# Graph attention start-up: x transposed as it lands and f corrected afterwards, the maximum and the first f1 row by products, h0 added to x behind the scaled rows

### What is the reference?

```python
xn = _layernorm(x)                       # N = 4096 rows, F = 128
feat_1 = xn @ a[:F];  feat_2 = xn @ a[F:]
e = leaky_relu(feat_1 + feat_2.T, 0.2)
U = softmax(where(adj > 0, e, NEG_INF), axis=1)
prop_u = U @ xn;  rowsum = sum(U * 0.5 * U, axis=1)
feat = threshold(coe[2] * (prop_u - xn * rowsum) + (1 - coe[2]) * (xn + prop_u - xn * rowsum))
pu = U @ feat
feat_odd2 = feat - coe[3] * pu
feat_even2 = pu + feat_odd2 * rowsum
feat_odd2 = coe[0] * feat_odd2 + (1 - coe[0]) * h0
x = x + coe[1] * feat_even2 + (1 - coe[1]) * feat_odd2      # coe = sigmoid(temp)
```

### What was edited?

TensorE transposes x itself as its parts land. f is the product of the raw rows with a, and VectorE subtracts mean times the column sums of a (a product with a matrix of ones) and multiplies by rstd. The maximum over partitions is a product of the broadcast column with the identity and a reduction along the row; the f1 row of group 0 is spread over the partitions in the same way, instead of through DRAM. The loads of a and temp go ahead of x. GpSimd adds h0 to x behind the scaled rows of the first pass, and x is stored ahead of load 16; up to there, the loads of adj use two buffers. Two edges instead of four are made ahead of f, and chunks 2 and 4 make one more each. In chunk 0 the comparison and masks come ahead of the row splits. The square root of the statistics goes behind the third copy of transposed x, and the scaling of h0 behind all eight.

```diff
@@ -963,6 +962,7 @@
     TURNS = (85, 101)
+    SPARED = 16
     W = (P + 2, P)
@@ -984,6 +984,8 @@
         f1t = num[0:NT, 0, 0:P]
+        ones = acc[:, 0, 0:P]
+        asum = sb("asum", [P, 2])
         temp = sb("temp", [P, 5])
@@ -1026,7 +1028,8 @@
         s_f1, s_f1T, s_f1s, s_f1d = sem("f1_ready"), sem("f1_transposed"), sem("f1_rows_copied"), sem("f1_in_dram")
-        s_fmax, s_fall, s_z = sem("f2_max_of_partitions"), sem("f2_max"), sem("exponents_ready")
+        s_fmax, s_fall, s_z = sem("f2_max_of_partitions"), sem("f2_maxima_spread"), sem("exponents_ready")
+        s_ones, s_asum, s_f1b = sem("all_ones_ready"), sem("a_summed"), sem("f1_of_group_0_spread")
         s_exp = sem("exponentials_ready")
@@ -1082,7 +1085,7 @@
         LOADS = [n for n in range(NB * NQ) if is_streamed(n)]
-        slot = [i % 4 if 8 <= i < NG * NQ - 4 else i % 2 for i in range(len(LOADS))]
+        slot = [i % 4 if SPARED <= i < NG * NQ - 4 else i % 2 for i in range(len(LOADS))]
         used = [[j for j in range(i) if slot[j] == slot[i]] for i in range(len(LOADS))]
@@ -1099,11 +1102,11 @@
             def _(sp):
+                sp.dma_start(a2[:, :], io["L0_gnn_a"]).then_inc(s_par, 16)
+                sp.dma_start(temp[:, :], io["L0_gnn_temp"].partition_broadcast(P)).then_inc(s_par, 16)
                 for i in range(NG // 2):
...
                     sp.dma_start(x[:, part, :], io["x"][:, part, :]).then_inc(s_x[i], 16)
-                sp.dma_start(a2[:, :], io["L0_gnn_a"]).then_inc(s_par, 16)
-                sp.dma_start(temp[:, :], io["L0_gnn_temp"].partition_broadcast(P)).then_inc(s_par, 16)
                 sp.dma_start(h0, io["L0_gnn_h0"]).then_inc(s_h0, 16)
@@ -1127,13 +1130,13 @@
                 sp.wait_ge(s_f1d, 16)
-                f1_group(0)
                 f1_group(1)
-                sp.wait_ge(s_res, NG)
-                sp.dma_start(x_kept, x[:, :, :]).then_inc(s_saved, 16)
                 for i in range(EARLY + 2, NG * NQ):
...
                         f1_group(i // NQ + 1)
+                    if i == SPARED:
+                        sp.wait_ge(s_res, NG)
+                        sp.dma_start(x_kept, x[:, :, :]).then_inc(s_saved, 16)
                     load(i)
@@ -1179,14 +1182,11 @@
 
+                nc.gpsimd.memset(ones, 1.0).then_inc(s_ones, 1)
+                pool.wait_ge(s_w, 1)
                 pool.wait_ge(s_xn, NG)
+                pool.wait_ge(s_xnT, NG)
                 pool.wait_ge(s_h0s, 1)
-                for g in range(NG):
-                    nc.gpsimd.tensor_tensor(tiles(x, g), tiles(x, g), h0[:, g * TPG:(g + 1) * TPG, :], ALU.add).then_inc(s_res, 1)
-                pool.wait_ge(s_fmax, 1)
-                nc.gpsimd.partition_all_reduce(fall[:, :], fmax[:, :], P, RMAX).then_inc(s_fall, 1)
-
-                pool.wait_ge(s_w, 1)
 
@@ -1198,9 +1198,12 @@
 
-                for k in range(2):
-                    for g in range(NG):
-                        scaled_rows(k, g)
+                for g in range(NG):
+                    scaled_rows(0, g)
+                for g in range(NG):
+                    nc.gpsimd.tensor_tensor(tiles(x, g), tiles(x, g), h0[:, g * TPG:(g + 1) * TPG, :], ALU.add).then_inc(s_res, 1)
+                for g in range(NG):
+                    scaled_rows(1, g)
 
@@ -1214,15 +1217,18 @@
                 nc.scalar.activation(coe[:, :], temp[:, :], ACT.Exp, scale=-1.0).then_inc(s_exp, 1)
-                core.rstd_scalar(1)
-                act.wait_ge(s_h0, 16)
-                act.wait_ge(s_cf, 1)
-                nc.scalar.activation(h0, h0, ACT.Copy, scale=cf[:, 1:2]).then_inc(s_h0s, 1)
                 for g in range(NG):
...
                     nc.scalar.copy(xnt[g % 2], flat[g % TPG].rearrange("p (t f) -> p t f", f=P)).then_inc(s_xnc, 1)
+                    if g == 2:
+                        core.rstd_scalar(1)
+                act.wait_ge(s_h0, 16)
+                act.wait_ge(s_cf, 1)
+                nc.scalar.activation(h0, h0, ACT.Copy, scale=cf[:, 1:2]).then_inc(s_h0s, 1)
+                act.wait_ge(s_f1b, 1)
+                A.tick(nc.scalar.copy(f1g[:, 0, :], flat[2]))
                 act.wait_ge(s_z, 1)
@@ -1243,8 +1249,10 @@
                         act.wait_ge(s_m1, n - 1)
-                    if q == 0:
-                        act.wait_ge(s_f1g[kg % 2], (kg // 2 + 1) * 16)
+                    if n == 0:
+                        A.wait()
+                    elif q == 0:
+                        act.wait_ge(s_f1g[kg % 2], (kg // 2 + kg % 2) * 16)
                     for i in range(CJ):
@@ -1263,7 +1271,7 @@
                     kg, q = n // NQ, n % NQ
-                    if kg == 0:
+                    if kg == 0 and q:
                         hi_rows(0, q)
@@ -1291,6 +1299,8 @@
                     compare(n)
+                    if n == 0:
+                        hi_rows(0, 0)
                     if 1 <= kg <= HG and q == NQ - 1:
@@ -1314,11 +1324,11 @@
                 def transpose_group(g):
-                    pe.wait_ge(s_xn, g + 1)
+                    pe.wait_ge(s_x[g // 2], 16)
                     if g >= TPG:
...
                     for k in range(TPG):
-                        mm = nc.tensor.transpose(flat[g % TPG][:, k * P:(k + 1) * P], xf[:, g * TPG + k, :], core.id32[:, :])
+                        mm = nc.tensor.transpose(flat[g % TPG][:, k * P:(k + 1) * P], x[:, g * TPG + k, :], core.id32[:, :])
                     mm.then_inc(s_xnT, 1)
@@ -1330,7 +1340,16 @@
                     mm.then_inc(s_fs, 1)
+                    if g == 0:
+                        pe.wait_ge(s_ones, 1)
+                        nc.tensor.matmul(flat[TPG + 1][:, 0:2], ones, a2[:, :], start=True, stop=True).then_inc(s_asum, 1)
                 pe.wait_ge(s_f1, 1)
+                for t in range(TPG):
+                    mm = nc.tensor.matmul(flat[2][:, t * P:(t + 1) * P], f1[:, t:t + 1].to_broadcast([P, P]), core.id32[:, :],
+                                          start=True, stop=True)
+                mm.then_inc(s_f1b, 1)
+                pe.wait_ge(s_fmax, 1)
+                nc.tensor.matmul(flat[3][:, 0:P], fmax[:, :].to_broadcast([P, P]), core.id32[:, :], start=True, stop=True).then_inc(s_fall, 1)
                 nc.tensor.transpose(flat[0][0:NT, 0:P], f1[:, :], core.id32[:, :]).then_inc(s_f1T, 1)
@@ -1412,20 +1431,27 @@
 
+                dve.wait_ge(s_asum, 1)
+                V.link(nc.vector.tensor_copy(asum[:, :], flat[TPG + 1][:, 0:2]))
                 done = 0
-                while done < EARLY:
+                while done < 2:
                     edge(done)
...
                 fb = flat[TPG][:, 0:2 * NT].rearrange("p (t c) -> p t c", c=2)
-                V.tick(nc.vector.tensor_copy(f1[:, :], fb[:, :, 0]))
-                V.link(nc.vector.tensor_copy(f2[:, :], fb[:, :, 1]))
+                for k, f in ((1, f2), (0, f1)):
+                    V.link(nc.vector.scalar_tensor_tensor(out=z[:, :], in0=core.mean[:, :], scalar=asum[:, k:k + 1], in1=fb[:, :, k],
+                                                          op0=ALU.mult, op1=ALU.subtract))
+                    V.link(nc.vector.scalar_tensor_tensor(out=f[:, :], in0=z[:, :], scalar=-1.0, in1=core.rstd[:, :],
+                                                          op0=ALU.mult, op1=ALU.mult))
+                    if k:
+                        nc.vector.tensor_reduce(fmax[:, :], f2[:, :], AX, ALU.max).then_inc(s_fmax, 1)
                 dve.sem_inc(s_f1, 1)
-                nc.vector.tensor_reduce(fmax[:, :], f2[:, :], AX, ALU.max).then_inc(s_fmax, 1)
                 V.tick(nc.vector.tensor_scalar(steep[:, :], f2[:, :], STEEP, None, ALU.mult))
+                dve.wait_ge(s_fall, 1)
+                V.link(nc.vector.tensor_reduce(fall[:, :], flat[3][:, 0:P], AX, ALU.max))
                 dve.wait_ge(s_f1T, 1)
                 nc.vector.tensor_copy(f1t, flat[0][0:NT, 0:P]).then_inc(s_f1s, 1)
-                dve.wait_ge(s_fall, 1)
                 V.tick(nc.vector.tensor_scalar(nfall[:, 0:1], fall[:, :], -1.0, None, ALU.mult))
@@ -1566,7 +1592,12 @@
                         done += 1
+                    if n in (2, 4):
+                        edge(done)
+                        done += 1
                     mask2(n)
+                    if n == 0:
+                        lo_rows(0, 0)
                     if 1 <= kg <= NG:
...
                             sums(kg - 1)

```

More of the change, by code:

```diff
@@ L28 @@
 AX = mybir.AxisListType.X
-RMAX = bass.bass_isa.ReduceOp.max
 P = 128
@@ L953, in attention_and_experts @@
 def attention_and_experts(core, io, f1_row, x_kept, x_rows, y_tok):
-    nc, x, V, G, sem = core.nc, core.x, core.V, core.G, core.sem
+    nc, x, V, A, G, sem = core.nc, core.x, core.V, core.A, core.G, core.sem
     RING = 4
```

### Where does the old version spend its time?

How to read it: one execution, slowest core, us unless ns; L and a number is a source line. 1 busy time by engine, 2 the same in 40 slices (tenths; PEclk the granted TensorE clock), 3 DMA queues, 4 the chain that set the end, 5 groups by cost and what they waited for, 6 DMA issues and landing times. The chain is left out here.

```text
span 1220.3 us, 39283 instructions
## 1 busy us (share of the span) xinstructions
PE 1047.4 (86%) x15577; PEld 986.5 (81%) x15577; DVE 965.0 (79%) x2080; ACT 750.4 (61%) x1403; POOL 390.3 (32%) x415
## 2 busy tenths in 40 slices
PE   4289999999999999891799953989989865899996
PEld 4289999999999999891588842889989864788885
DVE  6499989998778997885678848666878675788887
ACT  3376676877786889451466636755665533566653
POOL 2451111110100007066766640000063626666610
PEclk9999999999999999995899985989999996899998
DMA  7479747786147615555332206569889822332141
GB/s 267 169 280 352 276 186 286 280 323 235 46 161 263 227 46 167 198 198 183 97 115 77 78 20 212 197 240 384 326 343 333 338 87 79 113 82 81 53 157 53
DMA packets 61453, 232.16 MB, mean 190 GB/s; under 512 B 11744, under 2 KB 24208, under 8 KB 40412
## 3 DMA queue, kind: packets, MB, share of 16 engines
q1 hardware_dynamic: 52188, 212.72, 48.1%
q0 software_dynamic: 9088, 16.94, 4.1%
HBM read 206.09 MB, written 25.35 MB: 190 GB/s over the span
## 5 line engine op out<-in xcount | busy, mean ns | idle before, releaser
L1366 PE MATMUL banks<-rowops,bytes 128*128 128x130 f16 (+1 forms) x8192 | 474.9, 220 | 33.2 <-DVE bytes L1477 33.2
L1366 PEld LDWEIGHTS banks<-rowops,bytes 128*128 128x128 fp8e4 x8192 | 472.5, 97 | 34.7 <-issue 27.3
L1250 ACT ACTIVATE pos<-f1g,col_steep 128x512 fp8e4<-128x512 f32 x512 | 321.2, 712 | 52.6 <-DVE bytes L1471 51.1
L2049 PE MATMUL banksb<-row_bytes,ah 128*128 128x129 f16 x1536 | 145.3, 226 | 9.8 <-DVE al L1907 9.7
L2049 PE MATMUL banksb<-row_bytes,al 128*128 128x129 f16 x768 | 140.8, 223 | 0.0
L763 ACT ACTIVATE ah<-banksb,b1b 128x256 f32<-128x256 f32 x220 | 92.1, 470 | 70.6 <-PE banksb L863 70.6
L2049 PEld LDWEIGHTS banksb<-row_bytes,ah 128*128 128x128 f16 x1536 | 123.8, 100 | 12.0 <-DVE al L1907 11.1
L1199 POOL TENSOR_TENSOR vd<-wide,col_wd 128x512 f32<-128x512 f32 x16 | 20.8, 1301 | 232.7 <-DVE wide L1525 186.2
L879 PE MATMUL banksb<-weights,row_bytes 128*128 (+1 forms) x880 | 94.5, 223 | 0.0
L487 POOL DMA_INDIRECT y_tok<-rowops,adj x78 | 80.4, 1030 | 43.1 <-ACT rowops L776 28.3
L763 ACT ACTIVATE rowops<-banks,b1a 128x256 f32<-128x256 f32 x156 | 65.2, 470 | 46.6 <-PE banks L863 46.6
(11 more groups left out here) (385 smaller groups left out, 1963.9 us busy)
## 6 DMA issues: line engine op xcount, KB each, us to landing
adj<-in_adj SPq DMA_DIRECT2D x70, 1024.0 KB, 5.4
x<-in_adj SPq DMA_DIRECT2D x26, 1024.0 KB, 6.8
wide<-in_adj SPq DMA_DIRECT2D x26, 1024.0 KB, 5.9
bytes<-in_adj SPq DMA_DIRECT2D x26, 1024.0 KB, 5.5
more_columns<-in_adj SPq DMA_DIRECT2D x12, 1024.0 KB
adj<-x_rows SPq DMA_DIRECT2D x39, 130.0 KB, 2.2
row_bytes<-x_rows SPq DMA_DIRECT2D x39, 130.0 KB, 2.2
wfb<-in_L_ffn_W SPq DMA_DIRECT2D x18, 256.0 KB, 6.3
```

What stands on the lines that cost most here:

```text
L1250: ins = nc.scalar.activation(pos[:, n % 2, i, :], f1g[:, kg % 2, :], ACT.Sigmoid, bias=steep[:, jt:jt + 1], scale=STEEP, saturate=False)
L1366: mm = nc.tensor.matmul(sums_of(kg, t, o), m[:, n % RING, j, t * P:(t + 1) * P], operand(k, q, j, o, h), start=first, stop=last, skip_grou ...
L2049: mm = nc.tensor.matmul(sums[g % 2][t], a[:, n % RING, j, t * P:(t + 1) * P], ry[:, q * CJ + j, h, :], start=False, stop=(q == NQ - 1 and ...
```

### How fast was the old version?

| | |
|---|---|
| median of 3 runs | 1221.12 us (1218.52 to 1221.86) |
| profiled execution | 1222.07 us, span 1220.3 us |
| TensorE busy in the span | 1047.4 us (86%), granted clock 0.943 |
| VectorE, ScalarE, GpSimd busy | 965.0, 750.4, 390.3 us |
| 0 to 16 us: TensorE, VectorE busy | 0.00, 10.05 us |
| 16 to 38 us | 20.35, 14.04 us |
| 38 to 60 us | 0.59, 8.76 us |
| 60 to 96 us | 30.66, 36.00 us |
| 96 to 130 us, 130 to 180 us: TensorE busy | 34.00 of 34, 50.00 of 50 us |
| 180 to 240, 240 to 300, 300 to 330, 330 to 400, 400 to 500 us | busy throughout |

### What was predicted before the run?

TensorE's unbroken mask products were taken to bound the streaming stage, with the start-up chain the limit before it. 12 us early at chunk 5, less about 4 and 1 us, was put at net 7.5 us: 1213.5 us, range 1208.5 to 1219.

### What happened to the run time?

The kernel now needs 0.76% more time.

The changed kernel takes 1232.4 us (median of 7 runs, 1225.40 to 1234.94) against 1221.99 us of the kernel before in the same session (7 runs, 1218.52 to 1226.45): ratio 1.0076, 95% interval 1.0050 to 1.0101. It is slower, where faster was forecast. The profiled execution took 1234.64 us, with a span of 1232.9 us.

The account below looks back on a forecast made before the run.

Parts of the forecast that it names:

- The gain at the start: Start-up chain: normalisation leaves it, f columns about 9 us earlier at 28.5 us, first mask 19 us earlier near 38 us.
- the square root: Start-up, amid the copies of transposed x: it should hold ScalarE some 2 to 3 us.
- the all-reduce on GpSimd: Start-up, ahead of the scaled rows: it goes, with the 6.74 us wait in which nothing visible held GpSimd.
- the head start: Start of the mask products: chunk 5 ready near 74 us, 12 us early.
- TensorE's unbroken run: Long streaming stage: mask products back to back from 85.96 us, so a head start there should carry to the end.
- What is given back: First masks and loads: additions cost about 4 us, store of x meeting loads about 1 us; net gain 7.5 us.
- the additions, moved behind the scaled rows: GpSimd's h0 additions, 13.86 us and hidden before, keep VectorE slow while TensorE needs masks: about 4 us.
- the meeting of the store of x with the loads: The store meets loads 15 to 18, with only two buffers up to there: about 1 us.
- The forecast's own rival: Additions stretch to 25 us, store and load 16 queue, two-buffer loads starve the first group: 1226 us; slower 0.06.

### Why was the prediction wrong?

**The gain at the start: right, in size and in cause.** The forecast put the f columns at 28.5 us, the scaled rows near 35, the first mask near 38 and the sixth chunk of mask products (chunk 5, counted from 0) near 74 us. Measured were 26.68, 33.45, 38.59 and about 73.6 us. Its sums are loose. The 28.5 us are 7 + 21.5, with nothing for the square root that it puts at 2 to 3 us; the square root cost this chain nothing, as TensorE began the transposes of one group every 2.45 us across it (12.49, 14.94, 17.39 us), and all eight groups took 20.6 us. And 12 us less 4 and less 1 leave 7, not the 7.5 us stated. Neither changes the outcome.

The forecast also let the all-reduce on GpSimd go, with the 6.74 us of idle time behind it in which it saw nothing that held the engine. That was right, but part of the 6.74 us had a visible reason: the column factors that the scaled rows need were ready only at 45.81 us, so 4.3 us up to 50.11 are without one. In the changed kernel the rows follow the factors by 0.14 us.

With the additions of h0 left out, x stored early and four load buffers kept, the head start arrived whole at the end: 1210.7 us against 1222.7 us of the kernel before, 12.0 us. That TensorE's unbroken run carries a head start through is thereby shown.

**What is given back: the step that failed.** The forecast priced the additions, moved behind the scaled rows, at 4 us, and the meeting of the store of x with the loads, with only two buffers, at 1 us. Together they cost 21.7 us (1232.4 with them, 1210.7 with neither), more than the 12 us gained, and this is the main cause of the slowdown. Both terms were too small: the additions measured 7.0 to 13.0 us, the late store with two buffers 8.8 to 14.7 us. The new transposes and products are not the cause: with the additions ahead of the scaled rows, the early store and four buffers, and all the rest of the change kept, the kernel took 1215.5 us, 7.2 us faster than before.

**Neither half is the cause alone.** Four medians make a square (the kernel before took 1222.0 us beside the changed kernel and 1222.7 us beside the other three):

| | two buffers, x stored ahead of load 16 | four buffers from load 8, x stored behind load 3 |
|---|---|---|
| additions behind the scaled rows | 1232.4 us | 1217.7 us |
| no additions | 1219.4 us | 1210.7 us |

The additions cost 7.0 us with four buffers (there in a form that takes 12.13 instead of 13.96 us) and 13.0 us with two. The buffers and the store cost 8.8 us without additions and 14.7 us with them. Taking away either one made the kernel faster than the kernel before, so neither alone would have turned the result. The forecast added the two as separate small terms.

That they make each other worse (21.7 us together, 15.8 as the sum of each alone) is at the edge of the noise, as each ratio is known to about 3 us, and no run isolates how. The traces suggest a link. An edge on VectorE sets a load buffer free, so a slowed VectorE also holds the loads up: 153 GB/s from 72.98 to 86.94 us, against 278 with the additions left out and the same two buffers. VectorE's waits for loads from 36 to 200 us come to the same with and without the additions (14.8 and 14.7 us), but TensorE's waits for the second mask of a chunk come to 21.1 instead of 14.6 us: without the additions it had masks in stock and ran for 8.00 of the 8 us from 87 to 95 us, with them for 6.61. The store, queued behind the load ahead of it, leaves at 95.10 us in the changed kernel; the same order sent it at 86.48 us when the additions were left out.

**Why 4 us was too little for the additions.** The forecast took VectorE to be as slow beside the additions as beside the scaled rows, where an edge took 2.06 instead of 1.21 us. But the scaled rows leave gaps, and in these VectorE's row splits ran at 0.68 us. The additions follow each other without one: every row split and mask took 1.75 us, about as long as an addition (1.71 us). Chunk 6 of the mask products started at 82.62 us, 9.0 us behind chunk 5; with the additions left out, seven chunks from chunk 5 on took 26.30 us, 3.8 us each. The Trainium skill, on its page "SBUF — State Buffer" (section "Who interferes with whom"), says that VectorE instructions with two SBUF inputs and GpSimd instructions that read SBUF contend, and that one waits for the whole of the other; this trace agrees, as VectorE got through one operation for each addition (operations start 1.68 us apart, additions are 1.71 us long).

**Why 1 us was too little for the store and the buffers.** With the additions left out, the store left at 86.48 us and took 12.2 us to land. The DMA was full meanwhile (share 1.00), and VectorE waited 2.66, 1.42 and 4.88 us for loads. TensorE's lead of 12 us at chunk 5 was 0.7 us behind chunk 90. With x stored behind load 3 and still two buffers, the longest wait for a load was 2.89 us and the lead behind chunk 90 was 6.9 us, in the one execution traced; with four buffers as well it was 11.6 us.

**TensorE's clock** is a smaller part. In 72.98 to 86.94 us the granted clock was 0.88 where the kernel before had 1.00: behind the wait of 4.93 us it was 0.50 from 82.62 to 85 us, the lower of its two levels (1.2 of 2.4 GHz). That chunk took 5.37 us, where the lone chunk at 127.16 us took 3.91 us. The engine had been idle ahead of it. So this comes on top of the waits; with neither additions nor late store the granted clock was 1.00 in the same stretch. With additions, four buffers and the early store, the clock behind the wait of 3.79 us was 0.50 for 5 us: 47 products instead of the 87 of full pace, a loss of 2.3 us.

**The chances.** The forecast's own rival named the stretched stage, the queued store and the starving buffers, at 1226 us, but slower got 6%. It was wrong on one point: the additions did not stretch to 25 us (13.96 us), VectorE did. With two terms that no row had measured beside the masks, 6% was too little.

**Left open:** 7.8 us of the lag stand behind chunk 90 in the trace, 10.4 us in the medians. Small further waits in the second pass (1.39 us ahead of one chunk, 3.99 instead of 3.10 us ahead of another) fit, but no run isolates them. How the cost of the late store and that of the two buffers divide is not settled either: with the store early, two buffers and no additions the median was 1216.6 us, in a spread of 1210.5 to 1223.0, and the only trace is of the fastest execution.

### What carries over to other kernels?

Before work is moved out of an idle start into a busy stage, count it at the price it has there: the operations of the engine that it slows, and the transfers that wait for those operations. Two losses that act on the same loop of "convert, free the buffer, load" need not add up from separate estimates; here four buffers and an early store made the additions cheaper, 7.0 instead of 13.0 us. When a start-up is shortened, moved work can be put where the shortened chain still waits, as with the additions ahead of the scaled rows. It has a price there too: the rows started at 38.08 instead of 33.45 us, and the kernel took 4.9 us more than with no additions (1215.5 for 1210.7).

### What was not expected of the hardware?

Beside a gapless row of GpSimd additions VectorE's operations of 0.68 us take 1.75 us; GpSimd pays as well, as the same addition takes 1.26 us ahead of the scaled rows and 1.71 us beside VectorE's row splits and masks. Beside the additions at 1.26 us, VectorE's small operations of 0.2 us take about 1.2 us. In the kernel before, an all-reduce over partitions recorded at 0.38 us stood between idle times of 5.64 us ahead of it and 6.74 us to the next GpSimd operation. Ahead of each stand two instructions that change GpSimd's configuration (at 37.3 and at 43.3 us); that these are what takes the time is not shown.
